# Two relus of a joint graph network: ScalarE in place of VectorE

### What is the reference?

```python
# layer 0 (first graph network)
agg = epsilon * x + adj @ x
h   = silu(rmsnorm(agg @ W1 + b1, rms_weight))        # 512 hidden features
out = h @ W2 + b2

# layer 2 (joint network), for each of 5 groups g of joints
def graph_conv(x, adj, W, b):
    A = adj + I; norm_adj = D^-1/2 A D^-1/2
    return relu(norm_adj @ (x @ W) + b)
h     = graph_conv(x[idx], adj[idx, idx], W1[g], b1[g])   # 256 hidden features
out_g = graph_conv(h,      adj[idx, idx], W2[g], b2[g])   # 128 features
fused[idx] += softmax(fusion_w)[g] * out_g
```

### What was edited?

The two maxima with zero are taken out of VectorE's program. ScalarE evaluates `Relu` in place on the same tiles: on `hg` after it has read the hidden blocks of both graphs of layer 0 and before the silu of the first, and on `og` between the silu of the first graph and the silu of the second. The semaphores keep their meaning: the bias add raises `hgb_sb` or `ogb_sb`, the relu raises `hg_sb` or `og_sb`.

```diff
@@ -888,8 +888,18 @@
                         act.wait_ge(norm_sb, 4 * (2 * t + s) + k + 1)
                         A(hT[s][:, k, :], hT[s][:, k, :], ACT.Silu, scale=rmsc[:, k:k + 1]).then_inc(silu_sb, 1)
 
+                if two_:
+
+                    act.wait_ge(hgb_sb, u + 1)
+                    A(hg[:, :, :, :].rearrange("p k g i -> p (k g i)"), hg[:, :, :, :].rearrange("p k g i -> p (k g i)"),
+                      ACT.Relu).then_inc(hg_sb, 1)
                 if one:
                     silu(0)
+                if two_:
+
+                    act.wait_ge(ogb_sb, u + 1)
+                    A(wide(og[0:GI, :, :]), wide(og[0:GI, :, :]), ACT.Relu).then_inc(og_sb, 1)
+                if one:
                     silu(1, (0, 1))
                 if two_:
 
@@ -1141,8 +1151,6 @@
                     V.tensor_tensor(hflat, bank[5][:, 0:n * 2 * JOINTS].rearrange("p (n i) -> p n i", n=n),
                                     gb1[:, :, :].rearrange("p k (g o) -> p (k g) o", o=1).to_broadcast([P, n, 2 * JOINTS]),
                                     ALU.add).then_inc(hgb_sb, 1)
-                    dve.wait_ge(hgb_sb, u + 1)
-                    V.tensor_scalar(hflat, hflat, 0.0, None, ALU.max).then_inc(hg_sb, 1)
                 if one:
                     dve.wait_ge(bdT_ps, t + 1)
                     for s in range(2):
@@ -1177,8 +1185,6 @@
                     V.tensor_tensor(og[0:GI, :, :], bank[6][0:GI, 0:2 * D].rearrange("p (s d) -> p s d", s=2),
                                     gb2[0:GI, :].rearrange("p (o d) -> p o d", o=1).to_broadcast([GI, 2, D]),
                                     ALU.add).then_inc(ogb_sb, 1)
-                    dve.wait_ge(ogb_sb, u + 1)
-                    V.tensor_scalar(og[0:GI, :, :], og[0:GI, :, :], 0.0, None, ALU.max).then_inc(og_sb, 1)
                 if one:
                     normalise(1, 0)
                     normalise(1, 1)
```

### What does the profiler show before the change?

The page is one execution under the profiler, slowest core; times in us unless marked ns, Lnnn a source line. Parts: engine busy times, 40 slices in busy tenths (PEclk is TensorE's granted clock), DMA queues, the critical chain, the costliest instruction groups (busy, mean ns, idle before and its releaser), DMA issues.

```text
span 511.5 us, 8732 instructions
## 1 busy us (share of the span) xinstructions
PE 469.8 (92%) x2880; PEld 358.3 (70%) x2880; DVE 366.1 (72%) x1203; ACT 257.0 (50%) x470; POOL 285.2 (56%) x395
## 2 busy tenths in 40 slices
PE   3989699999999999999999999999999999998890
PEld 2548366886589666986589766896589766895680
DVE  1135944976787868976788858976789758977665
ACT  3284238417853378417843378516853278516032
POOL 1146535942886448941877438942777428942522
PEclk9998999999999999999989999999989999999695
DMA  7606000600033001600024001500025001000011
GB/s 244 163 1 206 0 2 1 205 2 1 0 119 131 0 2 42 206 1 0 0 85 161 0 0 41 205 0 0 0 58 188 0 0 41 0 0 1 1 41 42
DMA packets 32588, 28.02 MB, mean 55 GB/s; under 512 B 4025, under 2 KB 24630, under 8 KB 32566
## 3 DMA queue, kind: packets, MB, share of 16 engines
q1 hardware_dynamic: 32566, 27.75, 17.0%
HBM read 23.55 MB, written 4.19 MB: 54 GB/s over the span
## 4 chain that ended last, share of the span: by engine, by line
PE 77%; DVE 15%; issue 3%; DMA 2%; ACT 2%; POOL 1%; SPq 0%; POOLq 0%; ACTq 0%; DVEq 0%
PE bank L492 11%; PE bank L612 11%; PE bank L526 10%; PE bank L480 9%; PE bank L555 6%; PE bank L473 5%; PE bank L720 4%; PE bank L509 3%; PE bank L535 3%; PE bank L624 3%; PE bank L701 3%; DVE x L1071 2%; DVE hT L1066 2%; PE bank L588 2%; DMA adjn_both<-adj 2%
## 5 line engine op out<-in xcount | busy, mean ns | idle before, releaser
L555 PE MATMUL bank<-w,hT 128*128 128x128 f32 x512 | 67.1, 281 | 1.4 <-ACT hT L889 1.4
L480 PE MATMUL bank<-adjT,x1s 128*128 128x512 f32 (+2 forms) x144 | 61.3, 547 | 4.5 <-DVE x1s L1232 4.5
L526 PE MATMUL bank<-aggT,w 128*128 128x512 f32 x128 | 63.8, 621 | 0.3
L555 PEld LDWEIGHTS bank<-w,hT 128*128 128x128 f32 x512 | 62.4, 196 | 1.8 <-ACT hT L889 1.8
L492 PE MATMUL bank<-adjT,xin 128*128 128x512 f32 x128 | 63.1, 606 | 0.0
L889 ACT ACTIVATE hT<-hT,rmsc 128x512 f32<-128x512 f32 x64 | 42.7, 714 | 37.7 <-DVE hT L1066 37.6
L612 PE MATMUL bank<-vs,adjT 128*128 128x128 f32 x512 | 61.4, 275 | 0.0
L612 PEld LDWEIGHTS bank<-vs,adjT 128*128 128x128 f32 x512 | 59.2, 192 | 0.1
L473 PEld LDWEIGHTS bank<-con,adjn_both 128*128 128x128 f32 x256 | 33.3, 149 | 35.8 <-issue 26.4
L847 ACT ACTIVATE hT<-bank,b1c 128x512 f32<-128x512 f32 x64 | 46.3, 723 | 19.4 <-PE bank L526 19.4
L812 ACT ACTIVATE adjT<-bank 128x512 f32<-128x512 f32 x64 | 37.8, 593 | 31.1 <-PE bank L473 31.1
(11 more groups left out here) (145 smaller groups left out, 975.3 us busy)
## 6 DMA issues: line engine op xcount, KB each, us to landing
adjn_both<-adj SPq DMA_DIRECT2D x15, 1024.0 KB, 7.7
xin<-x SPq DMA_DIRECT2D x16, 256.0 KB, 7.9
out<-yout SPq DMA_DIRECT2D x16, 256.0 KB, 2.3
adjn_both<-adj SPq DMA_DIRECT2D x2, 512.0 KB, 5.6
gw<-L_gnn_W SPq DMA_DIRECT2D x1, 640.0 KB
gw<-L_gnn_W SPq DMA_DIRECT2D x5, 128.0 KB
w<-L_gnn_W SPq DMA_DIRECT2D x2, 256.0 KB, 7.2
con<-shape_constants SPq DMA_DIRECT2D x1, 332.5 KB, 3.0
```

Of the source, the lines that this page charges most:

```text
L480: last = mm(bank[3 + s][:, lo * P:hi * P], x1s[r][s][:, j, :], adjT[r][s][:, j, lo * P:hi * P], start=(j == 0), stop=(j == NB - 1))
L526: mm(hidden_bank(s, k)[:, :], w1[:, k * P:(k + 1) * P], aggT[s][:, :], start=True, stop=True).then_inc(hid_ps, 1)
L555: last = mm(b[:, i * P:(i + 1) * P], hT[s][:, k, i * P:(i + 1) * P], w2[:, k, :], start=(k == 0 and i == 0), stop=(k == HB - 1 and i == NB ...
```

### What were the times without the change?

| what | value |
|---|---|
| time, median of 3 runs | 514.3 us (509.24 to 514.57) |
| span of the profiled execution | 511.5 us |
| TensorE busy | 469.8 us, 92% |
| VectorE busy | 366.1 us, 72% |
| GpSimd busy | 285.2 us, 56% |
| ScalarE busy | 257.0 us, 50% |
| chain that ended last | PE 77%, DVE 15%, issue 3%, DMA 2%, ACT 2%, POOL 1% |
| mean granted TensorE clock | 0.969 |

### What happened to the run time?

New time over old: 1.014, so slower.

The changed kernel took 525.7 us in the median (517.0 to 538.3) against 513.0 us before; the ratio is 1.014, with a 95% interval of 1.008 to 1.021. The ratio leaves out executions whose granted TensorE clock was markedly lower than in the others, so it is smaller than the quotient of the medians. The profiled execution, the quickest, has a span of 515.1 us.

A forecast was written before the change was run, and what follows sets the result against it. TensorE, 92% busy, was taken to carry most of the kernel, waiting on small stages around the joint network. Plus 1.3 minus 0.7 us a round, 4.2 in seven, plus a few tenths, took 514.3 to 518.7 us, range 514 to 525.

The forecast's parts named there:

- The first relu: Behind the last hidden block's reads on ScalarE, it ends near 319.15; product L720 starts about 1.3 us later each round.
- The second relu: ScalarE is idle there; VectorE's chain shortens by 0.9 us, and TensorE's 0.68 us wait before L569 gives about 0.7 back.
- The sum on the path: Over both relus: plus 1.3 minus 0.7 is 0.6 us a round, 4.2 us in seven rounds.
- the last round: Eighth round, with the joint network alone: a few tenths of a microsecond more.
- a lower granted clock: Longer waits of TensorE could lower its clock, widening the range upward; no size given.
- the second of the prediction's chances: Whole kernel: slower, chance 0.44, against 0.50 for within 1% and 0.06 for faster.
- The table load: A 1.28 us load ahead of each first relu would give about 528 us; held unlikely.
- the silu's load: On ScalarE, now behind the first relu, it still finishes before the first silu is wanted.

### Why was the prediction right in direction and too small?

**The main cause.** The relu of the joints' hidden values stood on ScalarE behind the reads of the last hidden block of the other graph, which TensorE hands over late. It ended some 0.5 us after those, and TensorE, which in VectorE's version had waited 0.17 us for its operand, waited 1.43 us in every round. With that relu placed ahead of the block, on the same engine, the kernel took 507.1 us (0.989 times the kernel before, where the changed kernel has 1.014), and the wait was gone from the seven common rounds. With this relu alone on ScalarE, behind the block, it took 533.7 us against 512.2. The wait, and the falls of TensorE's clock behind it, are what made the changed kernel slower.

**The first relu, forecast at plus 1.3 us a round.** Right: 1.26 us in the round at full clock with this relu alone, and the wait of 1.43 us against 0.17 is the same 1.26. It was to be read from the profile before: ScalarE's square of the last block ended at 318.53 us where the product had started at 317.83, so anything queued behind the square was late by its own length and the difference. The relu was taken as 0.6 us from another activation of that width and measured 0.617.

**The second relu, forecast at minus 0.7 us a round.** Right in kind, a little too large: 0.53 to 0.58 us with this relu alone on ScalarE. The prediction took all of the 0.68 us that TensorE waited at the end of VectorE's chain. VectorE lost the 0.9 us ahead of the normalisations, but the first of these then waited 0.25 us for the transposes on TensorE that spread the inverse norms. So the residual at the end of the chain started 3.29 us after the bias add instead of 3.84, and the weight load of the transposes that follow it kept 0.29 of its 0.84 us of idle time. With this relu alone on ScalarE the kernel took 505.7 us against 512.2.

**The sum on the path, forecast at 0.6 us a round.** Near: 0.71 us, 58.15 us after against 57.44 before, in rounds at full granted clock. Seven rounds make 5.0 us, where the prediction had 4.2. In the last round, where it added a few tenths, the product waited 1.42 us instead of 1.23.

**What the sum lacked is the clock.** The prediction named a lower granted clock only as a reason to stretch the range upward, with no time for it. Behind the new wait the clock fell in some rounds to 1.2 GHz for some seven microseconds, and such a round took about 61.1 us instead of 58.15. With redundant transposes put into the wait, so that TensorE was busy through it and the path no shorter, the kernel took 515.4 us; without them, on the same chip, 524.7 us. So by the medians 9.3 of the 11.2 us that the change cost there (524.7 against 513.5) go away when the engine is kept busy, and by the ratios to the kernel before (1.018 and 1.004) 6.8 of 9.0 us. These do not simply add to the 5.0 us of the path: the kernel before also has short falls (its profile shows two in these rounds, and its six intervals between products sum to 2.5 us over six at full clock), while with the wait filled those six intervals show none. The prediction's 4.4 us are near the path alone, 5.0 us. The measured ratio of 1.014 is 7.4 us, within the range; the median of all executions, 525.7 us, lies 0.7 us above its upper end. That 1.014 is over 1% fell to the second of the prediction's chances, 0.44 for slower, behind 0.50 for within 1%.

The Trainium skill, "TensorE: Matmul & The Clock Gate", Part 1, says that the gate sets the clock "based on how busy the PE has been recently". The trace agrees: 1.00 with the wait filled, 0.50 behind the empty one.

**The table load.** The prediction held it unlikely that the relu would bring a load of 1.28 us of its own, and none came: seven loads ahead of the silu before, seven after, none ahead of a relu. One remark beside it did not hold: that the silu's load, now behind the relu, still ends before the first silu is wanted. In the profile after the load ended at 321.96 us and the silu started at 321.97, while VectorE had normalised its first three blocks by 321.20. It cost nothing on the path, as TensorE came to the product that reads the silu only at 323.98. The Trainium skill, "ScalarE: Activation LUTs", section "Table sets: the hidden batching unit", has relu, identity and abs in every set as filler; the trace agrees, with 16 relus and no load for them.

**What stays open.** The first relu alone costs 21.5 us where its path explains 8.8, and most of the rest is the clock: it was 0.930 to 0.946 there in every execution and 0.960 to 0.969 in the kernel before, and in the profile falls cost some 9.5 us more than before over six rounds. Why more rounds fall than in the changed kernel is not shown. It has a second wait of TensorE (0.7 us ahead of the transposes) in the same round, but no run filled that wait too. Which rounds fall and which do not was not settled either, nor what brings the short falls of some three microseconds, which come also in kernels without the new wait (two in the six rounds before, four with the first relu placed ahead of the block).

### What carries over to other kernels?

When an operation moves to another engine, look first at what it will queue behind there: the end of the instruction ahead of it decides, not the engine's share of idle time (ScalarE was 50% busy here). A wait of TensorE costs its own length and, where the clock falls behind it, more (here 1.26 us a round, and 3 us more in a round with a long fall, 61.1 against 58.15 us); so a small new wait in a kernel that is 92% busy on TensorE deserves a price for the clock. A move made of two parts should be timed in parts: here one half gained 1.4% and the other lost 4.3%.

### What did the runs show of the hardware?

- Granted clock: TensorE idle for 1.43 us, then work without a gap, and the clock went to 1.2 GHz for some seven microseconds in some rounds; twelve redundant transposes of TensorE in that wait took the time from 1.018 to 1.004 times the kernel before. With TensorE busy for 3.00 of 3.00 us, a shorter fall to 1.2 GHz, of some three microseconds, followed too.
- VectorE's maximum with zero, 128x500 float32 in place, took 0.91 to 0.94 us in the seven common rounds, where a 128x512 addition of GpSimd (1.27 us) ran beside it, and 0.42 us in the last round, where GpSimd had only 128x6 operations. ScalarE's relu of the same tile took 0.617 us in all rounds. The maximum on the 125x256 tile took 0.90 to 0.92 us beside a 128x512 addition of GpSimd; with the first relu alone on ScalarE, two of its rounds had that addition already done, and there it took 0.34 us. No run was made to test that GpSimd's work causes the difference.
- The path was additive to within 0.05 us: plus 1.26 with one half, minus 0.53 with the other, plus 0.71 with both.
